# Segment sums of a graph network: destination blocks on half groups of 64 units, eight buffers of expanded rows

### Which function is being tuned?

```python
edge_index = jnp.stack([src, dst])
x = _layernorm(x + _L0_gnn_ref(x, edge_index, edge_attr_32, ...))   # gated messages, segment_sum
x = _layernorm(x + _L1_gnn_ref(x, edge_index, edge_weight))
x = _layernorm(x + _L2_gnn_ref(x, edge_index, ...))
x = _layernorm(x + _L3_gnn_ref(x, edge_weight, ..., src, dst))

# L1
dst, src = (edge_index[0], edge_index[1])
out = jax.ops.segment_sum(edge_weight[:, None] * X[src], dst, num_segments=N)
# L2, twice (h = x @ W1, then h = x @ W2)
agg = jax.ops.segment_sum(h[src] * norm[:, None], dst, num_segments=n_nodes)
# L3
agg = jax.ops.segment_sum(feat[src_idx] * affine[:, None], dst_idx, num_segments=feat.shape[0])
out = jnp.concatenate([feat, agg], axis=-1) @ mlp_w.T + mlp_b
```

### What was edited?

In the three passes a destination block now begins at a multiple of 64 units, not of 128. A group may hold two blocks, one in partitions 0 to 63 and one in 64 to 127; all units fit in 496 groups by destination instead of 544 (the order by source keeps 544). Each fold group is summed by eight 64-row matmuls into two PSUM banks and takes two additions into AGG, and the list of blocks has an entry for each half. The unit index has two comparisons and two matmuls a group. UR has eight buffers, in the place of MD instead of G, each with a semaphore.

```diff
--- before.py
+++ after.py
@@ constants @@
+UR_SLOTS = 8
+HUNITS = UNITS // 2
+DGROUPS = 496
+DROUNDS = DGROUPS // FR
+HLISTED = 2 * LISTED
...
-        CMP = Zf[0:RANKS, 512:512 + PAIR_GROUPS * P].rearrange("p (j e) -> p j e", e=P)
+        CMP = Zf[0:RANKS, 512:512 + 2 * PAIR_GROUPS * P].rearrange("p (j h e) -> p j h e", h=2, e=P)
...
-        UR = Gf[:, 0:4 * UNIT * F].rearrange("p (k f) -> p k f", k=4)
+        UR = MD[:, :, :].rearrange("p k t -> p (k t)")[:, 0:UR_SLOTS * UNIT * F].rearrange("p (k f) -> p k f", k=UR_SLOTS)
...
-            s_ur = [sem(f"s_ur{k}") for k in range(4)]
+            s_ur = [sem(f"s_ur{k}") for k in range(UR_SLOTS)]
...
+        def folded(n):
+            return SGROUPS * min(n, 1) + DGROUPS * max(n - 1, 0)
+        def added(n):
+            return SGROUPS * min(n, 1) + 2 * DGROUPS * max(n - 1, 0)
...
@@ sync: store of the expanded rows @@
-                sp.dma_start(units_dram[ds(i * (FR * UNITS) + r * UNITS, UNITS), 0:UNIT * F], UR[:, r % 4, :]).then_inc(s_ur[r % 4], 16)
+                sp.dma_start(units_dram[ds(i * (FR * UNITS) + r * UNITS, UNITS), 0:UNIT * F], UR[:, r % UR_SLOTS, :]).then_inc(s_ur[r % UR_SLOTS], 16)
@@ gpsimd: unit_gathers @@
-                with pool.Fori(0, SROUNDS // 2) as k:
+                with pool.Fori(0, DROUNDS // 2) as k:
                     round_(k * 2, 0)
                     round_(k * 2 + 1, 1)
+                if DROUNDS % 2:
+                    round_(DROUNDS - 1, 0)
@@ tensor: unit_index, agg_pass @@
-                for j in range(PAIR_GROUPS):
-                    last = mm(PS[6][:, j:j + 1], CMP[:, j, :], DEL[:, ds(d[j], 1)], start=True, stop=True)
+                for j in range(PAIR_GROUPS):
+                    for h in range(2):
+                        last = mm(PS[6][:, j:j + 1], CMP[:, j, h, :], DEL[:, ds(d[2 * j + h], 1)], start=(h == 0), stop=(h == 1))
...
+            def fold_halves(n, i, r):
+                pe.wait_ge(fold_hot, i * FR + (folded(n) + r + 1))
+                pe.wait_ge(fold_added, i * (2 * FR) + (added(n) + 2 * r - 2))
+                for u in range(UNIT):
+                    for h in range(2):
+                        own = slice(HUNITS * h, HUNITS * h + HUNITS)
+                        last = mm(PS[2 * (r % 4) + h][:, 0:F], HOT[r % 4][own, u, :], RD[own, r % DR_SLOTS, u * F:(u + 1) * F], start=(u == 0), stop=(u == UNIT - 1))
+                last.then_inc(fold_sum, 1)
...
-                with pe.Fori(0, SROUNDS) as i:
+                with pe.Fori(0, DROUNDS) as i:
...
-                        fold_group(p - 1, i, r, [RD[:, r % DR_SLOTS, u * F:(u + 1) * F] for u in range(UNIT)])
+                        fold_halves(p - 1, i, r)
@@ scalar: unit_pass @@
-                        act.wait_ge(s_ur[r % 4], i * 64 + 16 * (SGROUPS // 4 * (p - 2) + r // 4 + 1))
-                        act_fn(UR[:, r % 4, :], PS[2 + r % 4][:, 0:UNIT * F], ACT.Copy).then_inc(e_ev, 1)
+                        act.wait_ge(s_ur[r % UR_SLOTS], i * (16 * FR // UR_SLOTS) + 16 * (SGROUPS // UR_SLOTS * (p - 2) + r // UR_SLOTS + 1))
+                        act_fn(UR[:, r % UR_SLOTS, :], PS[2 + r % 4][:, 0:UNIT * F], ACT.Copy).then_inc(e_ev, 1)
@@ vector: tables of block starts @@
-            step(v.tensor_scalar(TOT_I[0], PS[3][:, P:P + NREAL], float(UNITS - 1), None, ALU.add))
+            step(v.tensor_scalar(TOT_I[0], PS[3][:, P:P + NREAL], float(HUNITS - 1), None, ALU.add))
...
-            step(v.tensor_single_scalar(TOT_I[1], TOT_I[0], 7, ALU.logical_shift_right))
+            step(v.tensor_single_scalar(TOT_I[1], TOT_I[0], 6, ALU.logical_shift_right))
@@ vector: unit_steps @@
                 for j in range(PAIR_GROUPS):
-                    last = v.tensor_scalar(CMP[:, j, :], iota_row[0:RANKS, :], VST[:, ds(d[j], 1)], STEP[0:RANKS, ds(i * PAIR_GROUPS + j, 1)],
-                                           ALU.subtract, ALU.is_ge)
+                    for h in range(2):
+                        own = slice(HUNITS * h, HUNITS * h + HUNITS)
+                        last = v.tensor_scalar(CMP[:, j, h, own], iota_row[0:RANKS, own], VST[:, ds(d[2 * j + h], 1)], STEP[0:RANKS, ds(i * PAIR_GROUPS + j, 1)],
+                                               ALU.subtract, ALU.is_ge)
@@ vector: fold @@
+            def half_adds(n, i, r, b):
+
+                dve.wait_ge(fold_sum, i * FR + (folded(n) + r + FR + 1))
+                for h in range(2):
+                    dve.wait_ge(fold_added, i * (2 * FR) + (added(n) + 2 * r + h + 4))
+                    sums = AGG[:, ds(b[2 * (r % 4) + h], 1), 0:F].rearrange("p b f -> p (b f)")
+                    v.tensor_tensor(sums, sums, PS[2 * (r % 4) + h][:, 0:F], ALU.add).then_inc(fold_added, 1)
...
+                def adds(i, r, b):
+                    if n:
+                        if r % 4 == 0:
+                            b = fold_blocks(dhalf_row, i * (2 * FR) + 2 * r)
+                        half_adds(n, i, r, b)
+                    else:
+                        if r % 8 == 0:
+                            b = fold_blocks(group_row, i * FR + r)
+                        group_add(i, r, b)
+                    return b
```

### What did one profiled run look like?

The page is one execution under the profiler, slowest core; times in us unless marked ns, Lnnn a source line. Parts: engine busy times, 40 slices in busy tenths (PEclk is TensorE's granted clock), DMA queues, the critical chain, the costliest instruction groups (busy, mean ns, idle before and its releaser), DMA issues.

```text
span 9361.0 us, 215454 instructions
## 1 busy us (share of the span) xinstructions
PE 7465.4 (80%) x45191; PEld 6232.7 (67%) x45192; DVE 5647.6 (60%) x18630; ACT 3600.8 (38%) x11359; POOL 4975.6 (53%) x5119
## 2 busy tenths in 40 slices
PE   3788888887566777777789799888998887898887
PEld 2555555555355555555589788777788776798777
DVE  5777777776744444444478644666445666545666
ACT  4555555555332222222211444000443000546996
POOL 2777777776267777777710000777101776003773
PEclk6555555555655555555589899998999998999999
DMA  3555555555122222222267587557587556686555
GB/s 106 146 152 153 153 152 152 154 144 83 26 62 66 66 66 66 66 66 66 66 199 229 179 257 251 157 157 141 162 257 229 157 157 116 218 259 207 157 157 99
DMA packets 916786, 1347.67 MB, mean 144 GB/s; under 512 B 236099, under 2 KB 728861, under 8 KB 916607
## 3 DMA queue, kind: packets, MB, share of 16 engines
q1 hardware_dynamic: 592816, 754.91, 26.5%
q0 software_dynamic: 238880, 579.40, 25.0%
q10 hardware_dynamic: 85040, 12.78, 0.8%
HBM read 810.68 MB, written 535.77 MB: 144 GB/s over the span
## 4 chain that ended last, share of the span: by engine, by line
DMA 28%; issue 26%; POOL 18%; PE 13%; DVE 8%; ACT 3%; DVEq 3%; POOLq 1%; SPq 1%; ACTq 0%
DMA units_dram<-G 13%; POOL rows_dram L667 10%; PE banks L929 10%; DMA BIG<-units_dram,idx_u 7%; DMA G<-table,idx_st 6%; POOL G L597 4%; POOL BIG L606 3%; ACT G L1205 2%; DVE AGG L1389 2%; DVEq L1373 1%; DVE Z L1412 1%; PE banks L946 1%; DMA rows_dram<-H,idx_st 1%; DVE prod L1421 1%; DVE CT L1711 1%
## 5 line engine op out<-in xcount | busy, mean ns | idle before, releaser
L606 POOL DMA_INDIRECT BIG<-units_dram,idx_u x1632 | 1606.4, 984 | 2185.3 <-issue 2062.6
L667 POOL DMA_INDIRECT rows_dram<-H,idx_st x1664 | 1611.7, 969 | 516.0 <-issue 498.5
L597 POOL DMA_INDIRECT G<-table,idx_st x1664 | 1585.1, 953 | 548.3 <-issue 393.2
L929 PE MATMUL banks<-BIG,CT 128*128 128x96 f32 x8704 | 1208.8, 286 | 177.4 <-DVE CT L1711 95.3
L929 PE MATMUL banks<-BIG,S 128*128 128x96 f32 x8704 | 1200.8, 285 | 168.3 <-DVE S L1711 84.0
L929 PEld LDWEIGHTS banks<-BIG,CT 128*128 128x128 f32 x8704 | 1076.3, 196 | 296.6 <-DVE CT L1711 235.9
L929 PEld LDWEIGHTS banks<-BIG,S 128*128 128x128 f32 x8704 | 1075.5, 196 | 277.0 <-DVE S L1711 204.8
L1205 ACT ACTIVATE G<-banks 128x384 f32<-128x384 f32 x1632 | 800.3, 491 | 876.4 <-DMA units_dram<-G 743.4
L746 PE MATMUL banks<-WE,CT 32*128 32x192 f32 x3328 | 789.2, 596 | 388.4 <-DVE Z L1412 356.4
L1711 DVE TENSOR_TENSOR CT<-iota_row,BIG 128x512 f32<-128x512 f32 x1088 | 752.2, 691 | 482.9 <-DMA BIG<-units_dram,idx_u 401.7
L1711 DVE TENSOR_TENSOR S<-iota_row,BIG 128x512 f32<-128x512 f32 x1088 | 751.5, 691 | 371.0 <-DMA BIG<-units_dram,idx_u 341.8
(11 more groups left out here) (299 smaller groups left out, 11550.5 us busy)
## 6 DMA issues: line engine op xcount, KB each, us to landing
units_dram<-G SPq DMA_DIRECT2D x1632, 192.0 KB, 3.1
rows_dram<-blank SPq DMA_DIRECT2D x182, 600.0 KB
BIG<-rows_dram SPq DMA_DIRECT2D x272, 400.0 KB, 3.7
Z<-src_dram SPq DMA_DIRECT2D x306, 256.0 KB, 4.0
BIG<-dst_dram SPq DMA_DIRECT2D x416, 128.0 KB, 3.1
CT<-in_eaT SPq DMA_DIRECT2D x1664, 16.0 KB
G<-table,idx_st POOLq DMA_INDIRECT x1664
rows_dram<-H,idx_st POOLq DMA_INDIRECT x1664, 2.4
```

The lines of the kernel that those rows point to most:

```text
L597: return pool.indirect_dma_start(out=G[:, u, 0:width], out_offset=None, in_=src_table, in_offset=bass.IndirectOffsetOnAxis(ap=idx_st[:, u: ...
L606: pool.indirect_dma_start(out=RD[:, r % DR_SLOTS, :], out_offset=None, in_=units_dram, in_offset=bass.IndirectOffsetOnAxis(ap=idx_u[:, par ...
L667: pool.indirect_dma_start(out=rows_dram, out_offset=bass.IndirectOffsetOnAxis(ap=idx_st[:, u:u + 1], axis=0), in_=MSG[:, u, :], in_offset= ...
L929: last = mm(PS[r % 4][:, 0:F], HOT[r % 4][:, u, :], rows[u], start=(u == 0), stop=(u == UNIT - 1))
```

### How long did it take before?

| | before |
|---|---|
| median of 3 runs, us | 9381.93 (9380.91 to 9385.21) |
| profiled execution, us | 9362.82, span 9361.0 |
| PE / PEld busy | 7465.4 (80%) / 6232.7 (67%) |
| DVE busy | 5647.6 (60%) |
| ACT busy | 3600.8 (38%) |
| POOL busy | 4975.6 (53%) |
| chain that ended last | DMA 28%, issue 26%, POOL 18%, PE 13%, DVE 8% |
| granted TensorE clock, mean | 0.742 |

### Did it help?

Run time went down by 3.7%.

The changed kernel took 9040.0 us (median of four runs, 9019.8 to 9058.1) beside 9383.6 us before: a ratio of 0.963, 95% interval 0.961 to 0.966, or 344 us less. The forecast was 9125 us in a range of 9020 to 9300. The profiled execution took 9019.8 us.

A forecast was written before the change was run, and what follows sets the result against it. It took the four row buffers to hold the expansions and GpSimd's gathers the folds: -115 (expansions) - 186 (fewer gathers) + 45 (halves) + 5 (unit index) = -251 us, say 9125 us, range 9020 to 9300.

The forecast's parts named there:

- The expansions were held by the four buffers: Three expansion stages: ScalarE idles 242.7 us until a store has landed; 1.01 us a group, 0.51 allowed with eight buffers.
- What TensorE allows there: Expansions with eight buffers: TensorE bounds next at 0.93 to 0.95 us a group, saving 100 to 130 us, 115 taken.
- Fewer gathers, 1.29 us each: Three folds, held by GpSimd: 48 fewer gathers each at 1.29 us, 62 us a fold, 186 us saved in all.
- What the halves cost: Folds: a second addition and more register loads bring VectorE near GpSimd's 1.29 us; 0.03 us a group, 45 us lost.
- The halves run side by side: Folds on TensorE: half-height matmuls overlap, so a group stays near 1.1 us, below GpSimd.
- The feared case, 9940 us: Folds: halves don't overlap, sixteen passes make 1.87 us a group, +677 less 115; chance of a slower kernel 0.13.
- The longer unit index hides: Unit index: three small comparisons and matmuls more a pair, 208 pairs, hide behind the scatters; 5 us lost.

### Why was the prediction right, and where its terms were off?

**The main cause.** Two gains on separate stages. Eight row buffers take the wait for stores out of the three expansions: alone they brought the kernel from 9377 to 9193 us. Half groups take 48 gathers from each of three folds: alone they brought it from 9377 to 9226 us. Together the kernel went from 9384 to 9040 us, 344 us, where 251 us were forecast. (The forecast's sum from 9382 us gives 9131; it said 9125.)

**The expansions were held by the four buffers: right.** Before, ScalarE waited 243 of 530 us for stores; now it waits only for TensorE, and a stage takes 489 us instead of 552. With four buffers in the new place a stage took 554 us again.

**What TensorE allows there: right engine, term mis-sized.** The forecast read 0.935 us a group from sixteen weight loads in 1.87 us, took up to 0.95 and booked 115 us. Measured: 0.893 us a group and 190 us. The 1.87 us ends with the whole length of the last load, 0.192 us, which overlaps the next one's start in a longer run: 1.87 - 0.192 = 1.68 us for fifteen intervals is 0.112 us each, and eight of them are 0.895 us, the measured rate. It could have been read from that row. This is 75 of the 93 us by which the forecast saving fell short.

**Fewer gathers, 1.29 us each: right in kind, near in size.** The forecast divided a window that held the slow end of the fold. The 48 groups that went away held units: 488 filled groups became 440, and 56 empty ones stayed. At the steady 540/424 = 1.274 us they are worth 61 us a fold. The kernel's folds fell by 52, 56 and 53 us.

**What the halves cost: mis-sized, and by another way.** The forecast gave back 0.03 us a group, 45 us in all, because VectorE with a second addition and more register loads would come near GpSimd's 1.29 us. Measured in the steady part: 1.274 to 1.292 us, 0.018 x 440 = 8 us a fold, 24 in all. With the second addition left out the kernel came 47 us down, 0.036 us in each of 3 x 440 groups. (The 24 us are net: the old kernel's gathers were held up at times too.) But GpSimd never stood idle for VectorE: its idle time was 0.30 us before each gather, with one addition and with two. The gathers themselves got longer (0.99 us with two additions, 0.97 before in the steady part, 0.95 with one). Each long gather began while VectorE's comparison for HOT, a tensor_tensor with both inputs in SBUF, was in progress, and took 0.82 us plus what was left of it; gathers that began under an addition took 0.945 us. The Trainium skill, page SBUF — State Buffer, section SBUF: two separate sides, tells of a port pair that a VectorE instruction of two SBUF inputs shares with a GpSimd instruction that reads SBUF: the one that starts first holds it to its end, and the other waits. The trace agrees: the comparison has two SBUF inputs and lengthens the gather, which takes its row numbers from the tile idx_u, while the addition reads one operand from PSUM and does not. No run here took the comparison away.

**The halves run side by side: right.** Sixteen 64-row loads took the 0.97 us of eight 128-row ones. The forecast inferred it from four 32-row records in 1.01 us where it reckoned 1.28 for one after another, a thin reading; the starts of these records show it better, as they come in pairs 0.007 us apart. The feared case, 9940 us, came in another way: with the loop over the halves put outside, the kernel took 9906 us. But there the passes overlapped as well (halves of neighbouring groups). What cost 292 us a fold was a granted clock of 0.50 from start to end of it, about 160 us, and 0.26 us more a group at that clock. The forecast named the loss and not its mechanism; that the numbers agree is chance.

**The longer unit index hides: right.** The first expansion began at 5281.6 us, 1.9 us later than before. That is within the spread of the runs: in the kernel that changed only the buffers, with the old index, it began at 5300.7 us.

**Not seen at all:** each fold ends with 56 empty groups, which cost 1.73 us each and not 1.29 as long as every partition reads the same blank row. It changes nothing in the comparison, as both kernels have 56. With different rows for the empty places the changed kernel was 57 us faster; on the old kernel it was not run. It also made the changed kernel with 544 gathers a fold cost 251 us more than with 496, where 3 x 48 x 1.31 = 188 were expected.

### What carries over to other kernels?

When a ring of buffers holds a stage, divide the round trip by the number of buffers, and read the next engine's limit as the interval between starts in an unbroken run, not as run length over count. Before pricing fewer items, find out which ones go: real ones and empty ones can have different prices. Let empty places of a gather read different rows: one more instruction of index arithmetic was worth 57 us here. Where GpSimd issues gathers back to back, look at what VectorE is doing when each begins: here the gathers' length, and with it the fold, hung on that.

### What did the runs show of the hardware?

- An indirect gather in which all 128 partitions read one row of 1,568 bytes in DRAM is held by the DMA: 1.73 us a gather, DMA share 1.0 and 117 GB/s, against 1.29 us, 0.58 and 155 GB/s with different rows. Spread over 128 rows it ran at 0.57 and 156 GB/s.
- A gather of 128 rows that began while a VectorE tensor_tensor with two SBUF inputs (128x512 f32, 0.69 us) had more than 0.15 us to go took 0.82 us plus what was left, within 0.02 us (87 of 400 gathers in the changed kernel's first fold, up to 1.31 us); without that 0.95 us, also under an addition with one input in PSUM. The next gather followed 0.30 us later.
- Two 64-row matmuls into two PSUM banks, one after the other in the queue, cost together what one 128-row matmul does (0.97 us for sixteen and for eight weight loads). They overlap across groups too: with all of one half first, a group took 1.93 us at 1.2 GHz, beside 1.67 with the halves by turns.
- A fold that began with the clock at 1.2 GHz after a wait of 7.8 us rose to 2.4 GHz in one order of the same matmuls and stayed at 1.2 GHz for 960 us in the other, with TensorE busy all the time (all three folds of one execution).
